# Two graph convolutions with norms on eight cores: the fold matmul of the first norm and the first aggregations of y stand later in TensorE's program

### What is the reference?

```python
def hypergraph_conv(x, adj, W, b):          # x: [N,C,D], N = 128 graphs, C = 128 nodes
    H = (adj != 0).astype(x.dtype)
    w = adj.reshape(N, -1)[:, :C]
    xw = jnp.einsum('ncd,hd->nch', x, W)
    Dn = 1.0 / jnp.einsum('nce,ne->nc', H, w)   # 0 where the sum is not positive
    Be = 1.0 / H.sum(axis=1)
    m = Be[:, :, None] * jnp.einsum('nce,nch->neh', H, xw)
    return Dn[:, :, None] * jnp.einsum('nce,neh->nch', H, m) + b

h = jax.nn.relu(hypergraph_conv(x, adj, W1, b1))     # 512 -> 1024
h = layer_norm(h, gamma, beta)                       # the first norm
y = hypergraph_conv(h, adj, W2, b2)                  # 1024 -> 512
out = _layernorm(x + (y + x), axis=-1)               # the second norm, with the layer's own residual
```

### Which lines change?

In the first batch the fold moves from step 6 of the second projection to step 0 of the third; the column sums from step 1 to step 3 of the third; the first aggregation of y from behind the third projection to step 1 of the fourth. In the others the fold moves from step 0 (step 1 in the last batch) of the second projection to its step 5, and the first aggregation of y from step 2 (step 4 in the last) to step 6 of the third. The second and the later aggregations of y stay where they were, and no other engine's program changes.

```diff
-                if (i, ht) == (1, 6 if first else 1 if last_batch else 0):
+                if (i, ht) == ((2, 0) if first else (1, 5)):
                     statistics(b, last_batch)
-                if (i, ht) == (2, 1) and first:
+                if (i, ht) == (2, 3) and first:
                     column_sums()
                     weight_beta()
-                if (i, ht) == (2, 4 if last_batch else 2) and not first:
+                if (i, ht) == (2, 6) and not first:
+                    aggregate_y(b, of_batch[0])
+                if (i, ht) == (3, 1) and first:
                     aggregate_y(b, of_batch[0])
                 if (i, ht) == (3, 5) and first:
                     aggregate_y(b, of_batch[1])
...
                     project(b, i, piece, first, last_batch)
                     if not last_batch:
                         aggregate_x(b + 1, i)
-                    if i == 2:
-                        aggregate_y(b, of_batch[0 if first else 1])
+                    if i == 2 and not first:
+                        aggregate_y(b, of_batch[1])
                     if i == 3 and not last_batch:
                         aggregate_y(b, of_batch[2])
```

### What does the profiler show before the change?

How to read it: one execution, slowest core, us unless ns; L and a number is a source line. 1 busy time by engine, 2 the same in 40 slices (tenths; PEclk the granted TensorE clock), 3 DMA queues, 4 the chain that set the end, 5 groups by cost and what they waited for, 6 DMA issues and landing times.

```text
span 248.3 us, 3876 instructions; the slowest of 8 cores (244.7 to 248.3 us)
## 1 busy us (share of the span) xinstructions
PE 224.5 (90%) x1065; PEld 183.5 (74%) x1065; DVE 191.1 (77%) x365; ACT 114.0 (46%) x188; POOL 93.4 (38%) x87
## 2 busy tenths in 40 slices
PE   7559998949699999999999999997999999979991
PEld 7458886638488888867888888885888888858880
DVE  3516999999899859997666569995965467985982
ACT  2157995952132578650121587730213688600221
POOL 1034253996011246663101337851010359511023
PEclk9959999999999999999999999999999999999997
DMA  3995601600000000835000003100000004000012
GB/s 52 269 318 147 191 1 42 160 12 0 1 1 3 0 0 2 262 121 167 2 3 0 1 3 132 39 0 0 3 1 0 3 0 169 0 0 4 1 71 99
DMA packets 10213, 14.15 MB, mean 57 GB/s; under 512 B 848, under 2 KB 4944, under 8 KB 10192
## 3 DMA queue, kind: packets, MB, share of 16 engines
q1 hardware_dynamic: 10192, 13.91, 18.6%
HBM read 9.71 MB, written 4.19 MB: 56 GB/s over the span
## 4 chain that ended last, share of the span: by engine, by line
PE 50%; DVE 23%; issue 16%; DMA 4%; ACT 3%; POOL 1%; SPq 1%; DVEq 0%; POOLq 0%; ACTq 0%
PE p_main L443 8%; PE p_main L444 8%; PE p_main L445 8%; DVE rl L814 6%; PE p_at L309 5%; PE p_main L317 5%; PE p_main L318 5%; PE p_main L322 5%; DVE sums L705 4%; DMA t_sb<-w1t 4%; DVE w2l L671 2%; ACT rr L537 2%; DVE blocks L719 1%; PE p_agg L401 1%; PE p_agg L404 1%
## 5 line engine op out<-in xcount | busy, mean ns | idle before, releaser
L317 PE MATMUL p_main<-ath,w1h 128*128 128x512 f32 x128 | 51.5, 402 | 1.0 <-ACT rr L537 1.0
L443 PE MATMUL p_main<-w2h,rh 128*128 128x512 f32 x120 | 48.7, 406 | 3.1 <-DVE rl L814 2.5
L942 POOL TENSOR_TENSOR sums<-sums,rq 128x512 f32<-128x512 f32 x24 | 43.0, 1790 | 22.5 <-ACT rq L541 21.9
L318 PE MATMUL p_main<-ath,w1l 128*128 128x512 f32 x128 | 50.7, 396 | 0.0
L322 PE MATMUL p_main<-atl,w1h 128*128 128x512 f32 x128 | 49.9, 395 | 0.0
L445 PE MATMUL p_main<-w2h,rl 128*128 128x512 f32 x120 | 47.3, 395 | 0.0
L444 PE MATMUL p_main<-w2l,rh 128*128 128x512 f32 x120 | 47.3, 394 | 0.0
L814 DVE TENSOR_TENSOR rl<-rr,rh 128x512 fp32r<-128x512 f32 x32 | 29.8, 932 | 12.5 <-ACT rr L537 12.5
L913 POOL TENSOR_TENSOR small<-small,neghalf 128x1 f32<-128x1 f32 x16 | 11.6, 728 | 65.3 <-DVE small L786 65.3
L443 PEld LDWEIGHTS p_main<-w2h,rh 128*128 128x128 f32 x120 | 22.6, 188 | 9.1 <-issue 4.4
L317 PEld LDWEIGHTS p_main<-ath,w1h 128*128 128x128 f32 x128 | 24.4, 190 | 6.6 <-issue 1.2
(11 more groups left out here) (116 smaller groups left out, 340.1 us busy)
## 6 DMA issues: line engine op xcount, KB each, us to landing
x_sb<-x SPq DMA_DIRECT2D x4, 1024.0 KB, 7.5
out<-t_sb SPq DMA_DIRECT2D x3, 1024.0 KB, 4.4
adjt_sb<-adjt SPq DMA_DIRECT2D x8, 128.0 KB, 4.5
t_sb<-w1t SPq DMA_DIRECT2D x2, 512.0 KB, 11.3
resid<-w1t SPq DMA_DIRECT2D x2, 512.0 KB, 12.6
x_sb<-w2t SPq DMA_DIRECT2D x1, 1024.0 KB, 9.4
t_sb<-w2t SPq DMA_DIRECT2D x1, 1024.0 KB, 7.5
out<-t_sb SPq DMA_DIRECT2D x4, 256.0 KB, 2.0
```

The source lines that it names most:

```text
L317: pe.matmul(p_main[ht % MAIN][:], w1h[:, dt, cols], ath[:, dt], start=dt == 0, stop=False)
L318: pe.matmul(p_main[ht % MAIN][:], w1l[:, dt, cols], ath[:, dt], start=False, stop=False)
L443: pe.matmul(acc, rh[:, ht, rows], w2h[:, ht, piece.cols], start=ht == 0, stop=False)
L942: pool.tensor_tensor(sums[:, 1], sums[:, 1], rq[:, ht % RS], ALU.add).then_inc(sumsq_steps, 1)
```

### How fast was the old version?

| what | value |
| --- | --- |
| median of 3 runs (lowest to highest) | 249.37 us (249.31 to 249.89) |
| profiled execution, slowest core: span from first to last instruction (its own device time is not listed) | 248.3 us |
| spans of the eight cores | 244.7 to 248.3 us |
| TensorE matmuls busy | 224.5 us, 90% of the span |
| VectorE busy | 191.1 us, 77% |
| ScalarE, GpSimd busy | 114.0 us (46%), 93.4 us (38%) |
| the chain that ended last | TensorE 50%, VectorE 23%, issue 16%, DMA 4% |
| one step of `project` (three matmuls of 512 columns), start to start | 0.70 us (129.80 and 130.49 us) |

### What was predicted before the run?

TensorE was taken to bound the kernel in the projections. By batch, -0.6 + 1.0 - 0.5 + 0.8 gave +0.7 us, a little more for engines starting shortly after their releasers: 250.2 us, range 249.0 to 251.0.

### Faster or slower?

The kernel now needs 1.5% more time.

| what | before | after |
| --- | --- | --- |
| median (lowest to highest) | 249.5 us (249.31 to 249.89, 4 runs) | 253.41 us (252.8 to 254.14, 4 runs) |
| ratio to before, 95% interval | | 1.0151 (1.0126 to 1.0175) |
| profiled execution: slowest core's span, and the execution's own time | 248.3 us (own time not listed) | 252.2 us of 253.69 us |

The changed kernel is 1.5% slower, 3.9 us.

The account below looks back on a forecast made before the run.

Parts of the forecast that it names:

- the likeliest outcome: Whole kernel: slower by over 0.3%, chance 0.48, against 0.37 for within 0.3% and 0.15 for faster by over 0.3%.
- -0.6: First batch: TensorE gets 1.4 us ahead, but x's aggregation can't start before its operand's split ends; 0.6 us gained.
- +1.0: Second batch: almost nothing to regain at the fold, and TensorE waits 1.0 us for the residual add; 1.0 us lost.
- -0.5: Third batch: 1.0 us of waiting for the residual add, less the fold's old wait of 1.46 us; 0.5 us gained.
- +0.8: Last batch: residual add ends at 234.64 against y's second aggregation at 233.84; 0.8 us lost.
- the new wait: Middle batches, y's second aggregation: the fold moves 3.49 us against 2.50 of slack, so TensorE waits 1.0 us.
- carried to the end: Last batch: the 0.8 us lost at y's second aggregation stays unchanged to the kernel's end.
- The other side: VectorE's chain closes up over a microsecond per batch, second aggregations don't wait, 4.9 us return: 244.5 us; no separate chance given.

### Why the prediction had the direction and missed the size

The kernel became slower, as was forecast as the likeliest outcome, but by 3.9 us where 0.7 was summed up, and 253.41 us lies outside the range of 249.0 to 251.0.

**The main cause.** The fold stands later, so VectorE's chain behind it (norm, shift, y, split, residual add) starts later, and TensorE then waits for the residual add that frees the one accumulator of the second aggregation: 1.0, 1.0 and 1.7 us in the last three batches. Behind that wait in the last batch TensorE's granted clock falls from 1.00 to about 0.5 on six of eight cores, and the next projection costs 1.6 us more. With the last batch's two positions put back alone, 2.2 us of the 3.9 returned; with the second aggregations of the two middle batches moved out of the way of the add, each of these batches gave back 1.2 us. By batch, on the median core, the forecast had -0.6, +1.0, -0.5 and +0.8 us, and the traces have +0.6, +0.7, +0.4 and +2.4.

**Right: the new wait.** The forecast had TensorE wait 1.0 us for the residual add in each middle batch; the waits are 0.98 and 0.99 us. In the second batch +1.0 was forecast and +0.7 measured; 0.1 to 0.2 us of the difference is the fold's own wait there, which was not counted. In the last batch +0.8 up to the second aggregation was forecast and +0.8 measured (from 39.22 to 39.98 us since the batch's start).

**Wrong: "carried to the end" in the last batch.** The forecast passed the 0.8 us on unchanged, without asking what a wait does to TensorE's clock. On the slowest core the clock was 0.53 from 236.0 to 239.5 us, and the 256-column matmuls started every 0.21 us instead of 0.12. Seven matmuls put into the wait as filler, whose result nobody reads, which left the wait itself as long, kept the clock at 1.00 and brought the stretch from the second to the third aggregation from 6.23 to 4.71 us on the median core. These are the two levels of the clock, 1.2 and 2.4 GHz. The Trainium skill, "TensorE: Matmul & The Clock Gate", Part 1 (The HAM clock gate), says that the throttled state is the default and that activity releases it; this case's rows agree, as the same matmuls ran at the high level once TensorE had been fed instead of idle. The metric is the slowest core, so it can be enough that some cores lose the clock.

**Wrong: -0.6 in the first batch.** The forecast held that VectorE's chain behind the fold hardly moves there, so that TensorE gets ahead until the split of x's aggregation stops it. That was read on a core whose clock had held through an earlier wait of 2.5 us for VectorE, in the first projection. On most cores the clock falls behind that earlier wait, and in the old order the slower matmuls merely used up the wait at the fold: before the change a core with the clock held (core 0) and one with it lowered (core 1) took 37.3 and 37.4 us from the batch's last hidden tile to the next batch's first, and the fold waited 1.90 us on the first and 0.30 on the second:

```profile
64.35 0.38 PE L384 MATMUL p_prep<-block_sums,fold 128*128 128x32 f32 x2 [1.90 <-DVE block_sums L723]
```

```profile
62.68 0.38 PE L384 MATMUL p_prep<-block_sums,fold 128*128 128x32 f32 x2 [0.30 <-DVE block_sums L723]
```

In the new order there is nothing to use up. In the changed kernel's profiled execution the clock fell there on all eight cores; the fold came 1.8 us later behind the last hidden tile and VectorE's first y 0.9 us, so the column sums waited 0.5 us and the next aggregation of x 0.7, and the batch grew by 0.6 us. With filler in the earlier wait VectorE's first y came when it did before the change, and the same stretch was 37.05 us: 0.3 less than before, which is half of the -0.6.

**Wrong for the cores as they came: -0.5 in the third batch.** The 1.46 us credited there as the fold's wait is one core's. On four cores of the kernel before the fold waited about 1.5 us, and the batch took 54.4 us; on the other four TensorE waited 0.2 to 0.5 us at the transposes of the operator, some microseconds ahead, the fold waited only 0.2, and the batch took 53.7 to 54.0. TensorE's timeline of one core of each kind, in the kernel before: first core 0, whose fold waits, then core 1, which waits at the transposes:

```profile
162.27 0.38 PE L297 MATMUL p_prep<-ident,g_sb 128*128 128x128 f32 x2
162.49 0.38 PE L297 MATMUL p_stat<-ident,g_sb 128*128 128x128 f32 x2
...
170.24 0.38 PE L384 MATMUL p_prep<-block_sums,fold 128*128 128x32 f32 x2 [1.48 <-DVE block_sums L723]
```

```profile
161.52 0.41 PE L297 MATMUL p_stat<-ident,g_sb 128*128 128x128 f32 x2 [0.23 <-DVE g_sb L654]
...
167.94 0.38 PE L384 MATMUL p_prep<-block_sums,fold 128*128 128x32 f32 x2 [0.18 <-DVE block_sums L723]
```

In the changed kernel's profiled execution all eight cores waited at the transposes. There the later fold regains almost nothing and the new 1.0 us comes on top: 54.6 to 54.8 us, 0.8 more than such cores took before, and +0.4 between the medians of all cores. The forecast does hold for the other kind: in the three runs that changed only the first or the last batch, 15 of the 24 cores did not wait at the transposes, and their third batch took 53.9 us, 0.5 less than such cores before; the other nine took 54.6 to 54.8. So the term was right for the core that it was read on and wrong for the mixture of cores. What decides which kind a core is was not tried, and that all eight were of the dearer kind in one execution may be chance.

**The other side** named in the forecast, VectorE closing up so that the second aggregations don't wait, did not occur: behind the fold VectorE's chain kept its length (4.9 us from fold to the first y in the second batch before, 4.85 after).

### What carries over to other kernels?

A wait taken out of an in-order engine is gained only if the chain behind the moved instruction has slack: subtract the displacement from the slack at every later point that consumes its result, the reuse of an accumulator included. Then price the new wait with what TensorE's clock does behind it, and read each wait on all cores: one core's wait need not be another's, and an old wait may have been hiding slow matmuls. Filler matmuls in a wait tell the two prices apart.

### What was not expected of the hardware?

A pause of 1.7 us, in a program that kept TensorE busy for 91% of the span, lowered the granted clock to half for 3.5 us on six of eight cores, and not on the other two of the same execution. With the same wait it fell on three of the eight in the run with filler in the first batch alone, and on four in the run that moved only the middle batches' second aggregations. The fold's pauses of 1.5 us in the last batch of the kernel before, as long to within 0.2 us, had left the following matmuls at 0.23 us from start to start, with the clock at 1.00 on all eight cores. What makes the difference between the cores stays open.
